# Four heads per call of value matmuls, and GpSimd selects in place of mask matmuls

## The chip, the cores and the metric

One Trainium2 chip, one core of it. The metric is the device time of one execution in microseconds (us); lower is better. The kernel before has a median of 1239.45 us over three runs (1235.69, 1239.61, 1239.45).

## What is computed

The input is x of shape (4, 512, 128): a batch of 4 sequences of 512 tokens. Four residual blocks follow one another, all in float32:

```
x = x + attention_1(layernorm(x))   # latent keys and values, 16 heads of size 64, causal
x = x + block_2(layernorm(x))       # causal attention, 16 heads of size 8, rotary; then 8 experts, top 2
x = x + attention_3(layernorm(x))   # causal attention, 16 heads of size 8
x = x + ffn(layernorm(x))           # gated feed-forward, hidden 384
```

Each attention is, for every head: scores = q k^T * scale, keys later than the query masked out, softmax over the keys, times v. block_2 contains an attention of its own (called the second here) and the experts; attention_3 is the third.

## The kernel before

The five engines run programs written by hand, and counting semaphores set the order. All three attentions are built in the same way. For each of the 4 batches the scores are computed transposed: 128 keys on the partitions, up to 512 queries along a row. A pair of heads needs 8 blocks (key tile 0 with 512 queries, tile 1 with 384, tile 2 with 256, tile 3 with 128, for each head). They fill exactly five tiles of 512 columns (`PAIR_TILES = 5`), so a batch has 40 score tiles (`ST_TILES`), and a group of four heads (`GROUP = 4`) has ten. The first 128 columns of every block are the diagonal block, the only one in which some keys are later than their query.

One step n of a batch goes: TensorE computes score tile n (`scores`), then the row maxima's scores for a tile 15 steps ahead (`max_scores`; the first 25 steps work for this batch, the rest for the next), then whatever is sprinkled in for the next batch (transposes, projections), then the value matmuls of a tile three steps back (`LAG = 3`). VectorE reduces the maxima, splits them in three bf16 pieces and hands them back, ScalarE takes the exponential of score tile n from one of two PSUM banks (`ST_BANKS = 2`), GpSimd does its part on the result, and TensorE multiplies it with the values.

**First attention** (`attention`, `values`, tiles from `pair_tile`). The matmuls run in fp32r on high and low parts. For each block TensorE issues three matmuls (L915), then a bf16 matmul of the identity with `maskTb` (L916) that adds -1e30 to the later keys of the diagonal block, then a bf16 matmul that adds the row's shift (L918). ScalarE writes the exponential twice (`exponential`): `full` (f32) and `PH` (fp32r), and the second one increments `probs`. GpSimd (`low_part`, L779) forms `PL = full - PH` and increments `low`. `values` (L939) waits for `probs`, multiplies PH with the high and low values, waits for `low`, multiplies PL. `full`, `PH` and `PL` are rings of four tiles: the exponential of tile n waits for `low` and for `pv` of tile n-4. The rows of four heads at L1713 are divided on VectorE.

**Second and third attention** (`small_attention_of`, `small_values_of`, tiles from `small_tile`). Scores are bf16 products of stacked pieces; the exponential goes once into `PS`, a ring of ten tiles. GpSimd (`only_earlier`, L789) sets the later keys of the diagonal blocks to zero in place with an affine_select and increments `causal`. The value matmuls (L953) are f32, with 32 columns of weights (8 value columns, one column of ones, padding); head h writes PSUM partitions 32*(h mod 4) to 32*(h mod 4)+31. They are issued in calls: three calls per pair of heads (`PV_GROUPS = 3`, `PV_TILES = ((0, 1), (2, 3), (4,))`), 24 calls a batch (`PV_CALLS`), each three steps behind its last tile. In a call the blocks of the two heads alternate. Each f32 matmul shows as two records in the trace.

**The relay for the next batch** in these two attentions: VectorE writes the pieces of the next queries and keys (the last one at L1848), SyncE's queue writes them to HBM (L657), waits until all have landed, and reads them back stacked into QS and KS (L665, L672). From step 25 the maxima of the next batch read those stacks.

**Start.** GpSimd's queue loads six tables (`TABLES = 6`), `maskTb` the third; VectorE, TensorE and SyncE wait for all of them.

Of the kernel before, what the change touches and what calls it, by code (L numbers as in the profile page):

```python
# [7 lines left out]
F32 = mybir.dt.float32  # L8
# [29 lines left out]
CONSTS, TABLES = 3, 6  # L38
# [15 lines left out]
PV_CALLS = HEADS // 2 * PV_GROUPS  # L54
# [46 lines left out]
PV_TILES = ((0, 1), (2, 3), (4,))  # L101


def pv_call(n):

    return PV_GROUPS * (n // PAIR_TILES) + (0, 0, 1, 1, 2)[n % PAIR_TILES]


def pv_blocks(call):

    p, k = call // PV_GROUPS, call % PV_GROUPS
    at = [[(n % PS_RING, *block) for block in small_tile(n)] for n in (PAIR_TILES * p + t for t in PV_TILES[k])]
    return [block for blocks in zip(*at) for block in blocks]


def pv_step(call):

    return PAIR_TILES * (call // PV_GROUPS) + PV_TILES[call % PV_GROUPS][-1] + LAG


def group_calls(g):

    return PV_CALLS // GROUPS * (g + 1)

# [230 lines left out]
def program(nc, x, w_down, w_upv, w_qT, w_kT, w_out, ln1g, ln1b, w_small,  # L355
            ln2g, ln2b, w_gate, w1, b1, w2, b2, c_bo, f_gate, f_up, f_down,
            ident_d, mask_d, maskT_d, cos_d, sin_d, sel_d, ksel_d, tri_d, order_d, spot_d, iota_d, out):
    with ExitStack() as ctx:
# [87 lines left out]
        maskTb = sb("maskTb", [P, P], BF16)  # L446
# [61 lines left out]
        maxima_begun = sem("maxima_begun")  # L508
        last_rows = sem("last_rows")
# [51 lines left out]
        def small_phases(tag, work, products, last_own, norms, steps, last_steps=0):  # L561
            spills = 16 * (3 * PIECES - 1)
            end = [f"y{GROUPS - 1}", "yT", "out"]
            core = dict(scores=ST_TILES, probs=ST_TILES, causal=ST_TILES, pv=PV_CALLS, y=GROUPS, inverse=GROUPS)
            starts = dict(probs=ST_BANKS, pv=2 * PV_GROUPS, y=PV_BANKS)
            stacks = {f"stack{g}": (16 * STACK_READS, 0) for g in range(GROUPS)}
            stage = Stage.first(tag, work, norms=norms, step=(steps + 3, 0), pieces=(1, 0), split=(2, 0), spilt=(spills, 0),
                                **{k: (0, starts.get(k, 0)) for k in core}, **stacks)
            batches, names = [stage], lambda own, following, tail: small_names(own, following, tail)
            for b in range(B):  # L570
                def own(n, b=b):
                    return (old_names(n) if b > 0 else []) + (last_own(n) if b == B - 1 else [])

                if b < B - 1:
                    more = dict(step=steps + 3 * GROUPS + last_steps * (b > 0), pieces=GROUPS)
                    work = small_names(own, small_following(products), ["v"])
                else:
                    more = dict(step=3 * (GROUPS - 1) + 2 * last_steps, pieces=GROUPS - 1, var=0, rstd=0, normed=0, split=0,
                                spilt=0, **{f"stack{g}": 0 for g in range(GROUPS)})
                    work = small_names(own, None, end)  # L580
                before = batches[-1]
                batches.append(before.then(1, before.work.then(1, work), **core, **more))
            return batches[0], batches[1:-1], batches[-1]
# [7 lines left out]
                                      dict(scores=ST_TILES, probs=ST_TILES, low=ST_TILES, pv=ST_TILES, y=HEADS, summed=HEADS,  # L591
# [168 lines left out]
        def _(pool):  # L760
# [6 lines left out]
            for dst, src in ((identb[:, :], ident_d), (causal[:, :], mask_d), (maskTb[:, :], maskT_d),  # L767
# [7 lines left out]

            def low_part(s, b, n):
# [5 lines left out]
            nought = pool.to_reg(0.0)  # L782

            def only_earlier(s, b, n):
# [3 lines left out]
                blocks = blocks[:, [slice(0, 1), slice(0, 1), slice(0, 4, 3), slice(0, 4, 3), slice(0, 4, 2)][n % PAIR_TILES], :]  # L788
# [77 lines left out]
        def _(pe):  # L866
# [33 lines left out]
            def scores(s, b, n, passes, tile):  # L900
# [7 lines left out]
                for h, j, c, w in tile(n):  # L908
# [464 lines left out]
        def _(act):  # L1373
# [32 lines left out]
            def small_exponential(s, b, n):  # L1406
# [3 lines left out]
                act.wait_ge(s.pv.sem, s.pv.at(b, pv_call(n) - 2 * PV_GROUPS * PS_RING // (2 * PAIR_TILES) + 1))  # L1410
# [821 lines left out]
def constants():  # L2232
# [23 lines left out]
    return dict(ident=ident, mask=mask, maskT=causal.T, cos=cos, sin=sin, sel=sel, ksel=ksel, tri=tri, order=order.astype(np.float32), spot=spot.astype(np.float32), iota=iota.astype(np.float32))  # L2256
# [51 lines left out]
```

## Time and profile before

| | |
|---|---|
| median of three runs | 1239.45 us |
| the profiled execution's own time | 1237.18 us |
| its span | 1235.4 us |
| mean granted TensorE clock | 0.921 of full speed |
| TensorE matmul busy | 1040.2 us, 84% of the span |
| VectorE busy | 879.2 us, 71% |
| ScalarE busy | 586.9 us, 48% |
| GpSimd busy | 424.2 us, 34% |

The span is the time from the first to the last instruction of the profiled execution. Busy times are averages over stages with different limits. Matmuls are pipelined: a record's duration contains its way through the array, and several overlap, so what a matmul costs is read from the start of one to the start of the next. The first attention runs from about 60 to 517 us, the second from 548 to 804, the experts from there to 948, the third attention from 977 to 1187 and the feed-forward to the end.

### The profile page before, as it was taken

The numbers are of one execution on the slowest core, as the hardware profiler recorded it, in microseconds if no ns is written. First come the engines' busy times: TensorE is split into PE (matmuls) and PEld (weight loads), VectorE is DVE, ScalarE is ACT, GpSimd is POOL, SyncE is SP. The second block draws the span as 40 slices with busy tenths as digits, with TensorE's granted clock in tenths as the row PEclk, the third lists the DMA queues.
The fourth block names the chain that finished last, engine by engine and source line by source line (L and its number), as shares of the span: only waits on it lengthen the run. The fifth ranks groups of instructions, "written<-read, shape, count | busy, mean of one in ns | idle before, by whom it ended". The sixth has DMA issues, their size and how long they took to land.

```text
span 1235.4 us, 19804 instructions
## 1 busy us (share of the span) xinstructions
PE 1040.2 (84%) x6556; PEld 670.2 (54%) x6556; DVE 879.2 (71%) x2282; ACT 586.9 (48%) x1036; POOL 424.2 (34%) x585
## 2 busy tenths in 40 slices
PE   5799989998999889778999899536921799999987
PEld 3477767776777677553444445125920345445444
DVE  3778878887788689958797978741223887887833
ACT  3367746775677466513444344514600254545542
POOL 2055415542554255502222322117136132222310
PEclk9799999999999999977989999867965698999999
DMA  5000000000000000551212130004216030314001
GB/s 140 1 1 2 1 2 0 0 0 1 0 0 0 18 1 14 122 150 42 71 35 78 41 90 25 1 10 61 58 38 157 1 93 26 87 40 108 5 3 32
DMA packets 60804, 48.00 MB, mean 39 GB/s; under 512 B 14476, under 2 KB 57136, under 8 KB 60720
## 3 DMA queue, kind: packets, MB, share of 16 engines
q1 hardware_dynamic: 57888, 42.40, 12.8%
q0 software_dynamic: 2832, 4.58, 2.3%
q8 instruction: 41, 0.67, 0.2%
q14 instruction: 43, 0.35, 0.1%
HBM read 33.76 MB, written 12.58 MB: 38 GB/s over the span
## 4 chain that ended last, share of the span: by engine, by line
PE 61%; DVE 24%; issue 9%; POOL 3%; DMA 1%; ACT 1%; SPq 0%; DVEq 0%; POOLq 0%
PE values L953 10%; PE scores L915 8%; PE work L877 7%; PE values L939 7%; PE work L886 7%; PE scores L911 5%; DVE MX L1670 4%; DVE sums L1717 3%; PE work L1064 2%; PE values L1263 2%; POOL G L824 2%; PE scores L918 2%; PE work L888 2%; DVE yT L1713 1%; DVE H L1639 1%
## 5 line engine op out<-in xcount | busy, mean ns | idle before, releaser
L779 POOL TENSOR_TENSOR PL<-full,PH 128x512 fp32r<-128x512 f32 x160 | 206.2, 1292 | 280.2 <-ACT PH L1387 280.1
L1411 ACT ACTIVATE PS<-scores 128x512 f32<-128x512 f32 x320 | 187.1, 597 | 213.9 <-PE scores L911 213.5
L789 POOL TENSOR_SCALAR_AFFINE_SELECT PS<-PS 128x256 f32<-128x256 f32 (+1 forms) x320 | 122.9, 387 | 359.6 <-ACT PS L1411 359.1
L1670 DVE TENSOR_REDUCE MX<-work 128x1 f32<-128x512 f32 (+2 forms) x384 | 179.6, 505 | 62.7 <-PE work L888 61.3
L953 PE MATMUL values<-PS,VS 128*32 128x512 f32 (+3 forms) x1024 | 180.0, 457 | 2.2 <-DVE MX L1670 2.2
L886 PE MATMUL work<-KS,QS 72*128 72x512 bf16 (+3 forms) x512 | 144.2, 323 | 43.6 <-DVE MX L1670 18.5
L1386 ACT ACTIVATE full<-scores 128x512 f32<-128x512 f32 x160 | 95.5, 597 | 135.5 <-PE scores L918 133.9
L1662 DVE CUSTOM_DVE_ANT_0 work<-work,causal 128x128 f32<-128x128 f32 (+3 forms) x256 | 120.1, 506 | 34.3 <-PE work L886 33.3
L911 PE MATMUL scores<-QS,KS 108*128 108x512 bf16 (+3 forms) x512 | 127.9, 314 | 11.3 <-DVE QS L1694 6.3
L1717 DVE RECIPROCAL sums<-sums 128x128 f32<-128x128 f32 x128 | 120.8, 944 | 0.0
L888 PE MATMUL work<-causal,identb 128*128 128x128 bf16 x512 | 103.2, 233 | 0.0
L915 PE MATMUL scores<-QH,latH 128*128 128x128 f32 (+3 forms) x256 | 95.4, 373 | 7.8 <-DVE VL L1799 6.5
L911 PEld LDWEIGHTS scores<-QS,KS 108*128 108x128 bf16 x512 | 39.0, 100 | 109.6 <-issue 48.9
L1387 ACT ACTIVATE PH<-scores 128x512 fp32r<-128x512 f32 x160 | 94.6, 591 | 0.0
L939 PE MATMUL values<-PH,VH 128*128 128x128 f32 (+3 forms) x256 | 93.0, 424 | 2.0 <-ACT yT L1403 2.0
L886 PEld LDWEIGHTS work<-KS,QS 72*128 72x128 bf16 x512 | 52.6, 103 | 75.2 <-DVE MX L1670 23.2
L915 PE MATMUL scores<-QL,latH 128*128 128x128 f32 (+3 forms) x256 | 83.7, 327 | 0.0
L915 PE MATMUL scores<-QH,latL 128*128 128x128 f32 (+3 forms) x256 | 83.4, 326 | 0.0
L953 PEld LDWEIGHTS values<-PS,VS 128*32 128x32 f32 x1024 | 44.7, 111 | 67.4 <-issue 43.1
L918 PE MATMUL scores<-MT,selb 128*128 128x128 bf16 (+3 forms) x256 | 77.6, 303 | 0.0
L939 PE MATMUL values<-PL,VH 128*128 128x128 f32 (+3 forms) x256 | 67.1, 323 | 0.0
L1793 DVE TENSOR_TENSOR QL<-work,QH 128x512 fp32r<-128x512 f32 x64 | 44.0, 687 | 31.0 <-ACT QH L1447 31.0
(209 smaller groups left out, 2045.7 us busy)
## 6 DMA issues: line engine op xcount, KB each, us to landing
QS<-q_pieces SPq DMA_DIRECT2D x96, 96.0 KB
KS<-k_pieces SPq DMA_DIRECT2D x96, 96.0 KB
k_pieces<-piece SPq DMA_DIRECT2D x40, 128.0 KB, 2.4
q_pieces<-piece SPq DMA_DIRECT2D x24, 128.0 KB, 2.4
W<-in_w SPq DMA_DIRECT2D x1, 2048.0 KB, 8.2
exp_out<-sums SPq DMA_DIRECT2D x8, 256.0 KB, 2.3
rows_home<-yT SPq DMA_DIRECT2D x4, 256.0 KB, 2.3
out<-X SPq DMA_DIRECT2D x4, 256.0 KB, 2.3
```

Source lines behind the costliest of these rows:

```text
L779: nc.gpsimd.tensor_tensor(PL[:, n % P_RING, :], full[:, n % FULL_RING, :], PH[:, n % P_RING, :].bitcast(F32), ALU.subtract).then_inc(s.low ...
L789: nc.gpsimd.affine_select(blocks, blocks, [[0, blocks.shape[1]], [1, P]], ALU.is_ge, nought, base=0, channel_multiplier=-1).then_inc(s.cau ...
L886: last = pe.matmul(bank[:, c:c + w], q(h, i * P, (i + 1) * P), k(h, 0, w), start=True, stop=added)
L888: last = pe.matmul(bank[:, c + w - P:c + w], identb[:, :], causal[:, T - P:T], start=False, stop=True)
L911: last = pe.matmul(bank[:, c:c + w], passes[0][1](h, q0, q0 + P), passes[0][0](h, q0, q0 + w), start=True, stop=True)
L915: pe.matmul(bank[:, c:c + w], key(h, q0, q0 + P), q(h, q0, q0 + w), start=k == 0, stop=False)
L939: last = pe.matmul(pv[use % PV_BANKS][0:block.shape[1], T - w:T], block, part[:, n % P_RING, c:c + w], start=first, stop=final, skip_group ...
L953: last = pe.matmul(pv[g % PV_BANKS][row:row + COLS, T - w:T], VS[:, j, h, :], PS[:, slot, c:c + w], start=j == 0, stop=j == 2, skip_group_ ...
L1411: nc.scalar.activation(PS[:, n % PS_RING, :], st[n % ST_BANKS][:, :], ACT.Exp, scale=HD_S ** -0.5).then_inc(s.probs.sem, 1)
L1662: last = v.tensor_tensor_reduce(src[:, c:c + w], src[:, c:c + w], causal[:, T - w:T], 1.0, -3e38, ALU.add, ALU.max, MX[:, g % 2, i, h % GR ...
L1670: last = v.tensor_reduce(MX[:, g % 2, i, h % GROUP:h % GROUP + 1], src[:, c:c + w], AX_X, ALU.max, negate=True)
L1717: v.reciprocal(sums[:, p % 2, tokens], sums[:, p % 2, tokens]).then_inc(s.inverse.sem, 1)
```

## The change

Two things change. In the second and third attention a group of four heads takes the place of the pair: tiles 0 to 3 of a group hold key tile 0 of the four heads, tiles 4 to 7 their key tiles 1 and 3, tiles 8 and 9 key tile 2, two heads in each. A call of value matmuls covers four, four and two tiles, and its blocks go round the four heads; there are 12 calls a batch. The ring of ten tiles now holds one group instead of two pairs, and the exponential waits for the call of one group ago. In the first attention the mask matmul is gone, with its table; GpSimd zeroes the diagonal blocks of `PH` and of `full` before it subtracts, and `values` waits for `causal` instead of `probs`.

```diff
-CONSTS, TABLES = 3, 6
+CONSTS, TABLES = 3, 5
...
-PV_CALLS = HEADS // 2 * PV_GROUPS
+PV_CALLS = GROUPS * PV_GROUPS
...
 def small_tile(n):
 
-    a, k = 2 * (n // PAIR_TILES), n % PAIR_TILES
-    return [
-        [(a, 0, 0, 512)],
-        [(a + 1, 0, 0, 512)],
-        [(a, 1, 0, 384), (a, 3, 384, 128)],
-        [(a + 1, 1, 0, 384), (a + 1, 3, 384, 128)],
-        [(a, 2, 0, 256), (a + 1, 2, 256, 256)],
-    ][k]
-
-
-PV_TILES = ((0, 1), (2, 3), (4,))
+    a, k = GROUP * (n // GROUP_TILES), n % GROUP_TILES
+    if k < GROUP:
+        return [(a + k, 0, 0, 512)]
+    if k < 2 * GROUP:
+        return [(a + k - GROUP, 1, 0, 384), (a + k - GROUP, 3, 384, 128)]
+    h = a + 2 * (k - 2 * GROUP)
+    return [(h, 2, 0, 256), (h + 1, 2, 256, 256)]
+
+
+PV_TILES = (range(0, GROUP), range(GROUP, 2 * GROUP), range(2 * GROUP, GROUP_TILES))
...
-            starts = dict(probs=ST_BANKS, pv=2 * PV_GROUPS, y=PV_BANKS)
+            starts = dict(probs=ST_BANKS, pv=PV_GROUPS, y=PV_BANKS)
...
-            for dst, src in ((identb[:, :], ident_d), (causal[:, :], mask_d), (maskTb[:, :], maskT_d),
+            for dst, src in ((identb[:, :], ident_d), (causal[:, :], mask_d), 
                              (selb[:, :, :], sel_d), (ksel[:, :, :], ksel_d), (trib[:, :], tri_d)):
...
+            def only_keys_before(tile, n):
+
+                blocks = tile.rearrange("p (k c) -> p k c", c=P)
+                blocks = blocks[:, [slice(0, 1), slice(0, 4, 3), slice(0, 1), slice(0, 4, 2), slice(0, 4, 3)][n % PAIR_TILES], :]
+                return nc.gpsimd.affine_select(blocks, blocks.bitcast(F32), [[0, blocks.shape[1]], [1, P]], ALU.is_ge, nought, base=0,
+                                               channel_multiplier=-1)
+
             def low_part(s, b, n):
 
                 pool.wait_ge(s.probs.sem, s.probs.at(b, n + 1))
+                pool.sem_inc(tiles_taken, 1)
+                high, exact = PH[:, n % P_RING, :], full[:, n % FULL_RING, :]
+                only_keys_before(high, n).then_inc(s.causal.sem, 1)
+                only_keys_before(exact, n).then_inc(s.causal.sem, 1)
+                pool.wait_ge(s.causal.sem, s.causal.at(b, 2 * n + 2))
+                pool.sem_inc(tiles_taken, 1)
                 nc.gpsimd.tensor_tensor(PL[:, n % P_RING, :], full[:, n % FULL_RING, :],
                                         PH[:, n % P_RING, :].bitcast(F32), ALU.subtract).then_inc(s.low.sem, 1)
...
-                        pe.matmul(bank[:, c:c + P], identb[:, :], maskTb[:, :], start=False, stop=False)
-
                         last = pe.matmul(bank[:, c:c + w], selb[:, h % GROUP, :], MT[:, g % 2, q0:q0 + w],
                                          start=False, stop=True)
...
-                pe.wait_ge(s.probs.sem, s.probs.at(b, n + 1))
+                pe.wait_ge(s.causal.sem, s.causal.at(b, 2 * n + 1))
...
-                pe.wait_ge(s.causal.sem, s.causal.at(b, PAIR_TILES * p + PV_TILES[k][-1] + 1))
+                pe.wait_ge(s.causal.sem, s.causal.at(b, GROUP_TILES * p + PV_TILES[k][-1] + 1))
...
-                act.wait_ge(s.pv.sem, s.pv.at(b, pv_call(n) - 2 * PV_GROUPS * PS_RING // (2 * PAIR_TILES) + 1))
+                act.wait_ge(s.pv.sem, s.pv.at(b, pv_call(n) - PV_GROUPS * PS_RING // GROUP_TILES + 1))
```

## Rows read from the trace of the kernel before

**Rows 1.** Busy shares, granted clock by slice, and the chain's shares, from the page.
```profile
PE 1040.2 (84%) x6556; PEld 670.2 (54%) x6556; DVE 879.2 (71%) x2282; ACT 586.9 (48%) x1036; POOL 424.2 (34%) x585
PEclk9799999999999999977989999867965698999999
PE 61%; DVE 24%; issue 9%; POOL 3%; DMA 1%; ACT 1%; SPq 0%; DVEq 0%; POOLq 0%
```

**Rows 2.** Busy by stretch: length, PE, PEld, DVE, ACT, POOL busy us, clock, DMA, GB/s.
```profile
60.50:181.00 120.50, 116.60 (x710) 89.45 (x709) 97.87 (x255) 76.72 (x138) 52.30 (x41) 0.98 0.01 1
421.50:517.40 95.90, 89.63 (x588) 72.05 (x588) 83.61 (x194) 62.37 (x113) 55.51 (x43) 0.98 0.17 43
517.40:548.30 30.90, 18.72 (x115) 14.38 (x116) 17.48 (x38) 0.79 (x3) 0.79 (x2) 0.67 0.63 170
612.50:674.00 61.50, 57.12 (x389) 27.80 (x390) 50.71 (x131) 27.04 (x49) 17.57 (x42) 0.94 0.21 57
1141.40:1187.00 45.60, 43.26 (x313) 20.14 (x313) 28.92 (x76) 25.68 (x47) 15.45 (x41) 1.00 0.04 12
```

**Rows 3.** The mask matmuls as a group, and on TensorE's timeline.
```profile
L916 PE MATMUL scores<-maskTb,identb 128*128 128x128 bf16 x256 | 59.5, 232 | 0.0
...
342.95 0.23 PE L916 MATMUL scores<-maskTb,identb 128*128 128x128 bf16 x1
343.01 0.38 PE L918 MATMUL scores<-MT,selb 128*128 128x512 bf16 x1
```

**Rows 4.** GpSimd's groups: busy us, mean ns, idle us before.
```profile
L779 POOL TENSOR_TENSOR PL<-full,PH 128x512 fp32r<-128x512 f32 x160 | 206.2, 1292 | 280.2 <-ACT PH L1387 280.1
L789 POOL TENSOR_SCALAR_AFFINE_SELECT PS<-PS 128x256 f32<-128x256 f32 x192 | 82.1, 429 | 187.1 <-ACT PS L1411 186.7
L789 POOL TENSOR_SCALAR_AFFINE_SELECT PS<-PS 128x128 f32<-128x128 f32 x128 | 41.3, 324 | 172.5 <-ACT PS L1411 172.4
```

**Rows 5.** ScalarE's timeline, first attention: two exponentials five steps apart.
```profile
350.96 0.60 ACT L1386 ACTIVATE full<-scores 128x512 f32<-128x512 f32 x1 [1.06 <-PE scores L918]
...
363.18 0.60 ACT L1386 ACTIVATE full<-scores 128x512 f32<-128x512 f32 x1 [1.06 <-PE scores L918]
```

**Rows 6.** One VectorE line: ns min/median/max, first and last start.
```profile
L1713 DVE TENSOR_TENSOR yT<-yT,sums x128: 274/291/1402, 87.2 to 522.6; 128x128 f32<-128x128 f32 x128
```

**Rows 7.** Pieces of the chain of waits: start us, us, what.
```profile
322.64 0.91 PE work L877 x2
...
718.73 0.98 PE values L953 x4
...
720.87 0.99 PE values L953 x8
...
722.46 0.56 PE values L953 x4
```

**Rows 8.** Busy time by stretch inside batches of the second and third attention.
```profile
580.00:592.10 12.10, 10.83 (x58) 4.52 (x58) 7.84 (x16) 4.07 (x9) 2.62 (x7) 0.72 0.58 151
612.50:642.80 30.30, 27.18 (x173) 13.01 (x173) 28.05 (x80) 12.76 (x23) 9.51 (x20) 0.94 0.05 14
642.80:653.60 10.80, 9.54 (x57) 4.02 (x58) 7.83 (x16) 4.04 (x9) 2.62 (x7) 0.84 0.57 149
653.60:669.80 16.20, 16.20 (x130) 8.39 (x129) 13.19 (x32) 8.56 (x16) 4.62 (x13) 1.00 0.20 52
1028.00:1053.80 25.80, 23.69 (x148) 12.21 (x148) 21.46 (x54) 11.36 (x21) 7.32 (x18) 0.87 0.06 17
1172.50:1184.40 11.90, 11.90 (x81) 4.33 (x81) 2.70 (x8) 8.40 (x16) 4.62 (x13) 1.00 0.01 1
```

**Rows 9.** The chain of waits through the relay to the stacks.
```profile
702.89 0.70 DVE piece L1848
...
710.62 3.03 DMA KS<-k_pieces
```

**Rows 10.** The chain of waits at the start, the mask's load.
```profile
3.21 0.54 POOL maskTb L769
```

More of the change, by code:

```diff
@@ L89, in small_tile @@
 def small_tile(n):
-    a, k = 2 * (n // PAIR_TILES), n % PAIR_TILES
-    return [
-        [(a, 0, 0, 512)],
-        [(a + 1, 0, 0, 512)],
-        [(a, 1, 0, 384), (a, 3, 384, 128)],
-        [(a + 1, 1, 0, 384), (a + 1, 3, 384, 128)],
-        [(a, 2, 0, 256), (a + 1, 2, 256, 256)],
-    ][k]
-PV_TILES = ((0, 1), (2, 3), (4,))
+    a, k = GROUP * (n // GROUP_TILES), n % GROUP_TILES
[6 more added lines that the diff above has]
+PV_TILES = (range(0, GROUP), range(GROUP, 2 * GROUP), range(2 * GROUP, GROUP_TILES))
 def pv_call(n):
-    return PV_GROUPS * (n // PAIR_TILES) + (0, 0, 1, 1, 2)[n % PAIR_TILES]
+    return PV_GROUPS * (n // GROUP_TILES) + min(n % GROUP_TILES // GROUP, PV_GROUPS - 1)
 def pv_blocks(call):
-    p, k = call // PV_GROUPS, call % PV_GROUPS
-    at = [[(n % PS_RING, *block) for block in small_tile(n)] for n in (PAIR_TILES * p + t for t in PV_TILES[k])]
+    g, k = call // PV_GROUPS, call % PV_GROUPS
+    at = [[(n % PS_RING, *block) for block in small_tile(n)] for n in (GROUP_TILES * g + t for t in PV_TILES[k])]
     return [block for blocks in zip(*at) for block in blocks]
 def pv_step(call):
-    return PAIR_TILES * (call // PV_GROUPS) + PV_TILES[call % PV_GROUPS][-1] + LAG
+    return GROUP_TILES * (call // PV_GROUPS) + PV_TILES[call % PV_GROUPS][-1] + LAG
 def group_calls(g):
-    return PV_CALLS // GROUPS * (g + 1)
+    return PV_GROUPS * (g + 1)
 def turn_step(g):
@@ L356, in program @@
             ln2g, ln2b, w_gate, w1, b1, w2, b2, c_bo, f_gate, f_up, f_down,
-            ident_d, mask_d, maskT_d, cos_d, sin_d, sel_d, ksel_d, tri_d, order_d, spot_d, iota_d, out):
+            ident_d, mask_d, cos_d, sin_d, sel_d, ksel_d, tri_d, order_d, spot_d, iota_d, out):
     with ExitStack() as ctx:
@@ L445, in program @@
         causal = sb("causal", [P, T], BF16)
-        maskTb = sb("maskTb", [P, P], BF16)
         selb = sb("selb", [P, GROUP, P], BF16)
@@ L508, in program @@
         maxima_begun = sem("maxima_begun")
+        tiles_taken = sem("tiles_taken")
         last_rows = sem("last_rows")
@@ L590, in program @@
                                       before_second, FIRST_MAXIMA + ["v", "out"],
-                                      dict(scores=ST_TILES, probs=ST_TILES, low=ST_TILES, pv=ST_TILES, y=HEADS, summed=HEADS,
+                                      dict(scores=ST_TILES, probs=ST_TILES, low=ST_TILES, causal=2 * ST_TILES, pv=ST_TILES, y=HEADS, summed=HEADS,
                                            inverse=HEADS // 2 * TILES, rows=HEADS // 2 * TILES),
@@ L787, in only_earlier @@
                 blocks = PS[:, n % PS_RING, :].rearrange("p (k c) -> p k c", c=P)
-                blocks = blocks[:, [slice(0, 1), slice(0, 1), slice(0, 4, 3), slice(0, 4, 3), slice(0, 4, 2)][n % PAIR_TILES], :]
+                blocks = blocks[:, (slice(0, 1), slice(0, 4, 3), slice(0, 4, 2))[n % GROUP_TILES // GROUP], :]
                 nc.gpsimd.affine_select(blocks, blocks, [[0, blocks.shape[1]], [1, P]], ALU.is_ge, nought, base=0,
@@ L2255, in constants @@
     iota = np.broadcast_to(r + 1, (P, P))
-    return dict(ident=ident, mask=mask, maskT=causal.T, cos=cos, sin=sin, sel=sel, ksel=ksel, tri=tri, order=order.astype(np.float32), spot=spot.astype(np.float32), iota=iota.astype(np.float32))
+    return dict(ident=ident, mask=mask, cos=cos, sin=sin, sel=sel, ksel=ksel, tri=tri, order=order.astype(np.float32), spot=spot.astype(np.float32), iota=iota.astype(np.float32))
 def kernel(**inputs):
```

2 lines of the change are left out of this document (1 added, 1 removed).

## The prediction, made before the change was run

> **What bounds the kernel now.** I read the page first, then busy time by stretch, then the chain and the timelines. The page gives TensorE 84% of the span and the chain 61% TensorE, 24% VectorE [rows 1]. By stretch this splits in two. In the first attention TensorE is busy 116.6 of 120.5 us of a batch, VectorE 97.9, ScalarE 76.7, GpSimd 52.3: TensorE sets the pace with room on all others. In a batch of the second attention it is 57.1 of 61.5 us, but VectorE is at 50.7; in the last batch of the third attention TensorE has 43.3 of 45.6 and VectorE 28.9 [rows 2]. So TensorE time taken out of the first attention should come back whole, and time taken out of the others only until VectorE is the bound. The change takes TensorE time out of both.
>
> **First attention, the mask matmuls.** 256 of them go (4 batches x 64 blocks). Their mean record is 232 ns, but the next matmul starts 0.06 us after one starts (342.95, then 343.01) [rows 3], so they cost 256 x 0.06 = 15.4 us, which is nearly 4 us a batch. Ends: 0.23 us each, 59 us, if the record were the cost, which its overlap excludes; below, some of the 0.06 may only uncover the load of the next weights, so 8 us. I take 15.4.
>
> **First attention, the selects.** They run on GpSimd; 64 tiles have one diagonal block, 96 have two, and each tile is selected twice. By the same instruction in the later attentions (324 ns for one block, 429 for two) a tile's GpSimd work grows from 1.29 us by 2 x 0.32 or 2 x 0.43 to 1.94 or 2.15, mean 2.07 [rows 4]. The new wait for its own selects and the two semaphore increments have no row; 0.1 us is my value, 0 and 0.5 us the ends (half a microsecond would be more than a whole two-block select). So 2.2 us a tile, 2.0 to 2.6. Five steps take 363.18 - 350.96 = 12.2 us where batches are quickest in the steady part, 2.44 a step [rows 5], and 0.1 less without the masks: GpSimd stays below it, narrowly. What is queued behind the new wait is only the subtraction, and for that TensorE waits in its value matmuls three steps later, some 7 us, and ScalarE four tiles later. The added 0.9 us of latency fits. Where the cover is thin is the last batch, 95.9 us for 40 tiles, 2.4 a tile with stretches below and above [rows 2]; there the queue can fall behind, and part of that batch's 4 us stays unearned. I deduct 2.5 us. First attention: -13 us, between -15 and 0.
>
> GpSimd also holds up VectorE: an SBUF to SBUF multiply of 128 columns (L1713) takes 274 ns at best and up to 1402, about one subtraction longer [rows 6]. The subtractions are as many as before, and I charge nothing, since VectorE has 22 us to spare in a batch [rows 2]. The Trainium skill (GPSIMD Engine Reference, Key points) says that GpSimd shares its SBUF interfaces with VectorE and contends with two-input VectorE instructions. By that rule the 124 us of selects would stretch such instructions too; even 10% of it, 12 us over four batches, stays within that room.
>
> **Start.** One table load of 0.54 us leaves GpSimd's queue, which is on the chain there [rows 10]: -0.5 us, or 0 if the landings are what counts.
>
> **Second and third attention, TensorE's gain.** The three calls of a pair take 0.98, 0.99 and 0.56 us in the chain, 2.53 [rows 7]. Is that two heads side by side? A single f32 product of 512 columns over the whole array (L877, two records) takes 0.91 us; a call with two heads of 512 columns takes 0.98 [rows 7]. The second head costs almost nothing, so 32-column matmuls of different column groups run at the same time. The trace never has four. If four do as two do, a group's three calls take about 2.53 where two pairs took 5.06, and 4 x 2.53 = 10.1 us leave TensorE per batch. If at most two run at a time, nothing leaves but part of the switching into and out of the calls, some 0.07 us in each (0.98 - 0.91), 12 calls a batch: 0.8 us. I take 10.1, the value nearest to the row: it says that a column group more is nearly free. The Trainium skill (TensorE: Matmul & The Clock Gate, Measured speedup vs the span model) reports 2.38x for three column tiles. By an estimate from that page, four would give about 3.2x, a call of four 512-column heads 4 x 0.91 / 3.2 = 1.14 us, and the whole change would win some 6 us less.
>
> **How much of it becomes time.** I go through a batch by stretches and give TensorE's saving (10.1 / 8 = 1.3 us per five tiles) only as far as VectorE has idle time, since its work does not change [rows 8].
> - Start of the batch to the last piece of the next batch's keys, about 18 tiles, saving up to 4.6. VectorE idles 30.3 - 28.05 = 2.3 us in the second attention, 25.8 - 21.46 = 4.3 in the third. I take 1.8 for each of the four batches of the second, 3 for three of the third, 0.5 for its first batch: 16.7 us.
> - From there to step 25. Here the relay rules: from the last piece (702.89 + 0.70) to the stacks' landing (710.62 + 3.03) it is 10.1 us, all DMA and queue time [rows 9]. The stretch is 10.8 us in the batch shown and 12.1 in the longest, so only 0.7 to 2.0 us can go, though TensorE's work shrinks by 2: a DMA wait takes the place of the value matmuls. 1.1 x 6 batches, and 1.4 in each of the two last batches, which have no relay: 9.4 us.
> - Step 25 to the last exponential: TensorE busy 16.2 of 16.2, VectorE 13.19, so 3.0 at most; 2.5 x 6. In the last batch of the third attention VectorE has 2.7 of 11.9 and ScalarE 8.4: 3.5. In the last of the second the routing on VectorE rules: 1.5. Together 20 us.
> - After the last exponential two calls remain instead of three, about 0.9 us x 8 = 7 us.
> The sum is 53 us. The stretches lean on each other (four work banks, two score banks, a call that now waits for a fourth tile's select), and a TensorE with more gaps is granted less clock, as at 517.4 to 548.3, where it was busy 18.7 of 30.9 us at 0.67 [rows 2]. For both I deduct 6: -47 us. Ends: -10 and -68 (VectorE's idle all won).
> The ring of ten tiles now holds one group. Tile n needs the call that read tile n-10, issued four to six steps before: no new wait.
>
> **Sum.** 13 + 0.5 + 47 = 60.5 us off the profiled execution's own 1237.2 gives 1176.7; the median of the three runs is 2.3 us above that execution: 1179 us.
>
> **Rivals.**
> 1. Four column groups do not run together; a call of four heads takes what two calls took. For it: the trace shows only two, and four f32 streams ask twice the data of two. Against: the second was free. The small attentions then win the switches, 0.8 x 8 = 6.4 us and at most 10: 1239 - 13.5 - 10 = 1216, rounded. Chance 0.12.
> 2. The floors of VectorE and of the relay are higher than I read them, and GpSimd eats the first attention's gain: its tile costs 2.6 us, above the 2.34 of the quickest steps. Then 0 + 35: 1204. For it: VectorE is at 28.05 of 30.3 in a third of the stretches, and the added wait is unpriced. Chance 0.15.
> 3. Slower: GpSimd becomes the bound of the first attention and lengthens it. Place: two selects and a wait ahead of every subtraction, on PH and full, where ScalarE waits for `low` four tiles on. It decides from 120.5 / 40 = 3.0 us a tile; to lose all of the other gain (47 us over 160 tiles) it takes 3.3 us, that is 2.0 us for selects and wait where the rows say 0.78 plus a wait. If a select on the fp32r tile took 1.3 us (as a subtraction does) the tile were 3.9 us, 160 x 0.9 = 144 us more, less 47: about 1336. Against: the instruction works on no more data than in `PS`. Chance 0.04.
> 4. The clock falls in the small attentions for good. TensorE's share there goes from 57.1 / 61.5 = 93% to about 47 / 54.5 = 86%, well above the 61% of the stretch at 0.67 [rows 2]; at 0.72 a stretch was busy 89% [rows 8], so dips are expected, and are in the deduction. Losing half of the 47 gives 1203. Chance 0.05.
>
> **How the numbers follow.** Forecast (1160 to 1198) 0.61; rivals 0.12, 0.15, 0.04, 0.05; 0.03 is left for below 1160. The range to hold 8 in 10 is 1160 to 1206: the forecast with rivals 2 and 4, and rival 1 left out. A measurement of this kernel can tell about 0.3%, some 4 us, from no change. Faster 0.94; within 0.3% 0.02, if rivals 1 and 2 fall together; slower 0.04.
>
> **What would show it.** Records of L953 start in fours a few ns apart, and a call of 512 columns still takes about 1 us; in pairs, rival 1. L916 is gone and a batch of the first attention takes some 117 us; GpSimd is busy about 84 us in it, with its idle time still ended by ScalarE. If ScalarE waits for GpSimd there, rival 2 or 3. In the small attentions a batch of 61.5 us takes about 55, VectorE busy over 90% of it, and TensorE waits for the DMA into KS at step 25. The prediction is wrong if that batch stays above 59 us, or if the first attention gets longer.

## The result, and the profile after

The changed kernel takes 1206.43 us (median of four runs, 1203.65 to 1215.76) against 1237.95 for the kernel before beside it: ratio 0.9764, 95% interval 0.9735 to 0.9792. The forecast was 1179 us with a range from 1160 to 1206, and the median lies just above it. The direction was right; the gain, 29 us by the ratio and 31.5 by the medians, is about half of the 60 forecast. The profiled execution took 1203.65 us, span 1201.9; against the 1237.18 of before that is 33.5 us, and all sums below are made from these two.

First the page after, in the order of [rows 1]: busy time, the granted clock by slice, the chain by engine, the chain by line.

```profile
PE 971.8 (81%) x6268; PEld 642.4 (53%) x6300; DVE 892.8 (74%) x2282; ACT 585.6 (49%) x1036; POOL 529.9 (44%) x904
PEclk9799999999999999968898987666975589999999
PE 49%; DVE 33%; issue 10%; POOL 3%; ACT 2%; DMA 1%; another core or an unknown queue 0%; DVEq 0%; ACTq 0%; POOLq 0%
PE scores L927 8%; DVE MX L1680 8%; PE work L889 7%; PE values L949 7%; PE work L898 6%; PE values L963 4%; PE scores L923 3%; PE work L1074 3%; DVE sums L1727 3%; PE values L1273 2%; POOL G L836 2%; DVE QS L1704 2%; PE scores L928 2%; DVE MX L1676 2%; DVE yT L1723 2%
```

TensorE lost 68 us of busy time, the span 34. The chain of waits says where the rest is: TensorE's part of it went from 61% of 1235.4 us (754 us) to 49% of 1201.9 (589), 165 less; VectorE's from 24% (297) to 33% (397), 100 more. The line of the change for the better is small now (L963, the value matmuls, 4%), and the maxima on VectorE (L1680) have risen to the second place of the list, 8% where they had 4% (L1670).

The largest groups of instructions show the same. First, of the kernel before, the value matmuls, the small maxima and the divides of the first attention (busy us, mean ns | idle us before them and what ended it):

```profile
L953 PE MATMUL values<-PS,VS 128*32 128x512 f32 (+3 forms) x1024 | 180.0, 457 | 2.2 <-DVE MX L1670 2.2
L1670 DVE TENSOR_REDUCE MX<-work 128x1 f32<-128x512 f32 (+2 forms) x384 | 179.6, 505 | 62.7 <-PE work L888 61.3
L1666 DVE TENSOR_REDUCE MX<-work 128x2 f32<-128x512 f32 x64 | 44.0, 688 | 10.0 <-PE work L888 9.1
L1713 DVE TENSOR_TENSOR yT<-yT,sums 128x128 f32<-128x128 f32 x128 | 54.8, 428 | 1.7
```

The same groups after, and GpSimd's of the first attention (of before, [rows 4]):

```profile
L963 PE MATMUL values<-PS,VS 128*32 128x512 f32 (+3 forms) x1024 | 99.1, 491 | 0.2
L1680 DVE TENSOR_REDUCE MX<-work 128x1 f32<-128x512 f32 (+2 forms) x384 | 177.0, 504 | 35.9 <-PE work L900 34.9
L1676 DVE TENSOR_REDUCE MX<-work 128x2 f32<-128x512 f32 x64 | 44.0, 688 | 7.0 <-PE work L900 6.1
L793 POOL TENSOR_TENSOR PL<-full,PH 128x512 fp32r<-128x512 f32 x160 | 205.7, 1286 | 29.9 <-POOL full L781 29.5
L781 POOL TENSOR_SCALAR_AFFINE_SELECT PH<-PH 128x256 fp32r<-128x256 f32 (+1 forms) x160 | 60.7, 380 | 141.8 <-ACT PH L1397 141.1
L1723 DVE TENSOR_TENSOR yT<-yT,sums 128x128 f32<-128x128 f32 x128 | 76.8, 600 | 1.7
```

The value matmuls are down by 180.0 - 99.1 = 80.9 us, which is 8 x 10.1 as priced. VectorE's idle time before its maxima, almost all of it ended by TensorE's scores, is down from 72.7 to 42.9 us. These 30 us are the size of what the small attentions won; the other 43 stayed.

By stretch, after (columns as in [rows 2]): a batch of the first attention, the last one, a whole batch of the second attention with its three parts, one of the third.

```profile
60.50:178.50 118.00, 114.17 (x638) 87.19 (x644) 100.96 (x255) 76.24 (x138) 78.84 (x121) 0.97 0.00 1
415.80:542.30 126.50, 104.71 (x628) 81.84 (x634) 105.31 (x230) 63.34 (x115) 84.17 (x124) 0.89 0.29 74
600.60:658.90 58.30, 48.69 (x388) 25.48 (x389) 50.96 (x131) 26.91 (x49) 17.37 (x42) 0.91 0.23 60
600.60:631.10 30.50, 23.25 (x165) 11.91 (x165) 28.18 (x79) 12.75 (x23) 9.48 (x21) 0.94 0.07 17
631.10:641.40 10.30, 8.90 (x61) 4.25 (x62) 7.47 (x16) 3.86 (x8) 1.84 (x6) 0.67 0.55 148
641.40:655.50 14.10, 13.14 (x126) 7.17 (x125) 12.92 (x34) 8.60 (x17) 5.49 (x15) 1.00 0.25 66
1009.80:1062.20 52.40, 45.11 (x380) 23.91 (x377) 45.94 (x112) 26.91 (x49) 15.85 (x41) 0.93 0.26 66
```

Set them beside [rows 2] and [rows 8]. The batch of 61.50 us now takes 58.30, with VectorE busy for 87% of it. Its first part has not become shorter at all (30.3, now 30.5), though TensorE has 3.9 us less to do in it; its second gave 0.5 us, at a clock of 0.67 where it was 0.84; its third gave 2.1.

Summed over all eight batches (starts of the exponentials and the ends of the pieces in both traces; in the last batch of each attention, which has no pieces to write, step 17 stands for the last piece), us:

| stretch | before | after | won | forecast | at the lower clock, before -> after |
|---|---|---|---|---|---|
| start to last key piece | 213.0 | 203.3 | 9.7 | 16.7 | 27.2 -> 31.8 |
| to step 25 | 85.4 | 87.7 | -2.3 | 9.4 | 10.2 -> 43.6 |
| to the last exponential | 139.6 | 124.3 | 15.3 | 20 | 10.2 -> 20.5 |
| to the next batch | 25.2 | 20.3 | 4.9 | 7 | 0 -> 0 |
| coupling and clock | | | | -6 | |
| small attentions | 463.3 | 435.7 | 27.6 | 47 | 47.6 -> 95.9 |
| first attention (four batches) | 486.0 | 480.3 | 5.7 | 13 | 30.2 -> 40.6 |
| start | 62.3 | 61.9 | 0.4 | 0.5 | |

"At the lower clock" is the time for which the trace has TensorE at 1.2 GHz instead of 2.4. The "small attentions" are the second and the third. The four batches of the first attention took 121.1, 119.7, 119.6 and 125.6 us before and 118.7, 116.6, 118.6 and 126.5 after, the last of them counted up to the first exponential of the second attention: it lost 0.9 us.

Last, the value calls in the chain of waits after, two of 512 columns with four heads each (start us, us, what):

```profile
635.43 1.87 PE values L963 x16
...
647.06 1.00 PE values L963 x16
649.21 0.57 PE values L963 x8
```

At full clock a call of four heads takes 1.00 us, where one of two took 0.98 and 0.99 [rows 7]: four column groups (32 columns of weights each, one head in each) run at the same time. The one at 635.43 stands in the stretch with a mean granted clock of 0.67 and takes 1.87.

### The profile page after: what moved, and what is told of

Same layout as the page of the kernel before. It is cut to its first block, busy times and chain, and to the rows that moved or that the text cites. A ratio compares the mean times of both kernels' runs of the same rounds, so it can differ in the third digit from the quotient of the medians.

```text
span 1201.9 us, 20143 instructions
## 1 busy us (share of the span) xinstructions
PE 971.8 (81%) x6268; PEld 642.4 (53%) x6300; DVE 892.8 (74%) x2282; ACT 585.6 (49%) x1036; POOL 529.9 (44%) x904
## 4 chain that ended last, share of the span: by engine, by line
PE 49%; DVE 33%; issue 10%; POOL 3%; ACT 2%; DMA 1%; another core or an unknown queue 0%; DVEq 0%; ACTq 0%; POOLq 0%
PE scores L927 8%; DVE MX L1680 8%; PE work L889 7%; PE values L949 7%; PE work L898 6%; PE values L963 4%; PE scores L923 3%; PE work L1074 3%; DVE sums L1727 3%; PE values L1273 2%; POOL G L836 2%; DVE QS L1704 2%; PE scores L928 2%; DVE MX L1676 2%; DVE yT L1723 2%
## 5 line engine op out<-in xcount | busy, mean ns | idle before, releaser
L1680 DVE TENSOR_REDUCE MX<-work 128x1 f32<-128x512 f32 (+2 forms) x384 | 177.0, 504 | 35.9 <-PE work L900 34.9
L898 PE MATMUL work<-KS,QS 72*128 72x512 bf16 (+3 forms) x512 | 151.8, 338 | 57.7 <-DVE MX L1680 24.5
L923 PE MATMUL scores<-QS,KS 108*128 108x384 bf16 (+3 forms) x512 | 134.7, 328 | 20.8 <-DVE QS L1704 15.7
L781 POOL TENSOR_SCALAR_AFFINE_SELECT PH<-PH 128x256 fp32r<-128x256 f32 (+1 forms) x160 | 60.7, 380 | 141.8 <-ACT PH L1397 141.1
L900 PE MATMUL work<-causal,identb 128*128 128x128 bf16 x512 | 107.5, 240 | 0.0
L963 PE MATMUL values<-PS,VS 128*32 128x512 f32 (+3 forms) x1024 | 99.1, 491 | 0.2
L923 PEld LDWEIGHTS scores<-QS,KS 108*128 108x128 bf16 x512 | 43.6, 103 | 84.0 <-ACT PS L1421 36.1
L1723 DVE TENSOR_TENSOR yT<-yT,sums 128x128 f32<-128x128 f32 x128 | 76.8, 600 | 1.7
L928 PE MATMUL scores<-MT,selb 128*128 128x384 bf16 (+3 forms) x224 | 67.5, 301 | 0.0
```

Source lines behind the costliest of these rows:

```text
L898: last = pe.matmul(bank[:, c:c + w], q(h, i * P, (i + 1) * P), k(h, 0, w), start=True, stop=added)
L900: last = pe.matmul(bank[:, c + w - P:c + w], identb[:, :], causal[:, T - P:T], start=False, stop=True)
L923: last = pe.matmul(bank[:, c:c + w], passes[0][1](h, q0, q0 + P), passes[0][0](h, q0, q0 + w), start=True, stop=True)
L963: last = pe.matmul(pv[g % PV_BANKS][row:row + COLS, T - w:T], VS[:, j, h, :], PS[:, slot, c:c + w], start=j == 0, stop=j == 2, skip_group_ ...
L1680: last = v.tensor_reduce(MX[:, g % 2, i, h % GROUP:h % GROUP + 1], src[:, c:c + w], AX_X, ALU.max, negate=True)
```

## Experiments

Ratios are to the kernel before, run beside each; the change itself has 0.9764. A gain in us is one less the ratio, times that kernel's median (1237.9 to 1239.3), and a 95% interval is 2 to 5 us to either side.

**1 and 2. Each half alone.** The first keeps the mask matmuls and has only the calls of four heads; the second has only the selects, with pairs.

> The four-head calls alone, first attention as in the kernel before. Theory (the two parts add up; the traces give the small attentions 27 us and the first attention 6): ratio to before 0.978, some 27 us less. Rival (the parts help or hurt each other, by the clock for instance): outside 0.973 to 0.983.

> The selects in place of the mask matmuls alone, pairs of heads as before. Theory: 6 us less, ratio 0.995. Rival, my prediction's step: 13.5 us less, ratio 0.989.

Measured: calls of four alone 0.9785 (0.9750 to 0.9821), 1212.0 us; selects alone 0.9915 (0.9887 to 0.9944), 1230.1 us. So 26.6 and 10.5 us, 37 together, and 29 in one kernel. The 8 us between them are about as much as the intervals of the three ratios allow, so the halves may hinder each other a little. The calls of four by themselves give little more than half of the 47 forecast, and GpSimd's work in the first attention plays no part in that.

**3 and 4. What the selects cost.** The third leaves the masking of the first attention out altogether:

```diff
-                        pe.matmul(bank[:, c:c + P], identb[:, :], maskTb[:, :], start=False, stop=False)
```

The fourth has pairs, the mask matmuls and the selects as well, so that the selects cost and nothing pays for them.

> The kernel before without its mask matmuls and without any select: later keys are not masked in the first attention, so that part of the computation is left out. This is TensorE's half of the edit alone. Theory (the matmuls were worth what I priced, GpSimd takes half of it back): 13 to 15 us less, ratio 0.988. Rival (TensorE's time did not come back even without selects, through the clock or the batch ends): 6 us less, ratio 0.995, as with the selects.

> The kernel before with the two selects, the added wait and increments, and the mask matmuls kept too. This is GpSimd's half of the edit alone. Theory: it costs 7 to 9 us, ratio 1.006, lost at the batch ends where VectorE is held up and in the last batch. Rival (hidden work, as predicted but for 2.5 us): 0 to 2.5 us more, ratio 1.000 to 1.002.

Measured: 0.9888 (0.9857 to 0.9918) without any masking, so the matmuls are worth 13.9 us; the forecast took 15.4. With both, 1.0046 (1.0027 to 1.0065): the selects cost 5.7 us where the masks stay, and 13.9 - 10.5 = 3.4 where they are gone. The divides show a likely way, here in the trace of the kernel with both and then of the one with neither:

```profile
L1727 DVE TENSOR_TENSOR yT<-yT,sums 128x128 f32<-128x128 f32 x128 | 86.6, 677 | 1.7
```

```profile
L1712 DVE TENSOR_TENSOR yT<-yT,sums 128x128 f32<-128x128 f32 x128 | 52.7, 412 | 1.7
```

GpSimd's added work lengthens one and the same VectorE instruction: 412 and 428 ns on average without it, 600 in the changed kernel and in run 2, 677 with the masks kept. By the Trainium skill (GPSIMD Engine Reference, Key points) GpSimd shares its SBUF interfaces with VectorE and contends with instructions of two SBUF inputs: the traces agree, with these numbers. In the changed kernel that is 76.8 - 54.8 = 22 us over the four batches, in each of which VectorE had as much to spare.

The place of the loss is another matter. The profiled execution of run 3 has no selects at all; its first three batches took 117.8, 116.5 and 116.3 us, 3.2 to 3.3 less than before, and the last one 127.8 instead of 125.6, with 34 us at the lower clock where it had been 24. So a last batch that wins nothing does not need GpSimd's work; it goes with more time at the lower clock.

**5 and 6. Is it the clock?** Time at the lower clock doubled in the small attentions, which could be the cause of the missing gain or follow from it. Matmuls with a zero operand keep TensorE busy and change nothing in the output: one of 384 columns in each step of both small attentions (5); three in each of the first 20 steps of the second attention's batches, and in the steps from 25 on of its last batch (6). They stand right behind the scores, and so ahead of the maxima's scores that VectorE waits for.

```diff
+                    fill(s, n, 1)
...
+                for _ in range(count):
+                    pe.matmul(pv[g % PV_BANKS][:, 0:384], nil[:, :], causal[:, 0:384], start=k < GROUP, stop=k < GROUP,
+                              skip_group_check=True)
```

> The changed kernel with one extra matmul in every step of the second and third attention, right after the scores: zeros times zeros, 384 bf16 columns (0.16 us at full clock), into the values' bank of the group that is open; 40 a batch, 6.4 us of TensorE work. Theory (what is missing went to the granted clock, which stood at half for 96 us of the small attentions where it had been 48 before): the half-clock time falls back below 60 us and the kernel is no slower than the changed one, ratio 0.965 to 0.978. Rival (VectorE and the round trips to it set the pace, the clock is harmless): 0 to 6 us more a batch, ratio 0.985 to 1.0.

> As the one before, but the extra matmuls stand only where TensorE idles most: three in each of the first 20 steps of the four batches of the second attention, and in steps 25 to 39 of its last batch, none elsewhere. Clock theory: the second attention loses its half-clock windows and 5 to 12 us, ratio 0.966 to 0.974. Rival (VectorE): second attention 0 to 10 us longer, ratio 0.978 to 0.985.

Measured: 0.9895 (0.9858 to 0.9932) and 0.9846 (0.9804 to 0.9889), both slower than the change without them. Busy time of the sixth in a batch of the second attention, and of its part from the last piece to step 25:

```profile
606.50:666.90 60.40, 54.66 (x446) 30.13 (x445) 50.98 (x130) 27.12 (x49) 17.29 (x42) 0.97 0.21 58
637.80:646.20 8.40, 6.39 (x61) 3.39 (x61) 7.49 (x16) 4.00 (x9) 1.98 (x6) 1.00 0.49 140
```

and TensorE's waits for the stacks behind step 25 in this batch, the one before it and the one after it (us in total, times, longest):

```profile
PE work L900 <- DMA KS<-k_pieces: 2.0, 1, 2.0
```

```profile
PE work L900 <- DMA KS<-k_pieces: 3.4, 1, 3.4
```

```profile
PE work L900 <- DMA KS<-k_pieces: 1.9, 1, 1.9
```

The second stretch, at full clock, takes 8.4 us instead of 10.3, and then TensorE waits 2.0 us for the stacks, which it does in no batch of the changed kernel. Over the three batches the stretch is 6.5 us shorter and the waits behind it are 7.3 us: here a full clock wins nothing, since the relay's 10.1 us [rows 9] stand right behind it. The kernel before had such a wait once:

```profile
PE work L886 <- DMA KS<-k_pieces: 0.9, 1, 0.9
```

The third attention is different. Its stretch from the last piece to step 25 in the first two batches, in the changed kernel and then in run 5:

```profile
979.50:992.30 12.80, 10.31 (x71) 4.87 (x72) 9.44 (x23) 5.04 (x10) 2.39 (x7) 0.73 0.54 144
1032.90:1044.70 11.80, 8.81 (x71) 4.32 (x72) 9.35 (x23) 5.00 (x10) 2.39 (x7) 0.86 0.60 150
```

```profile
985.40:996.30 10.90, 8.39 (x77) 4.45 (x76) 9.16 (x23) 5.07 (x10) 2.39 (x7) 1.00 0.57 153
1040.40:1051.20 10.80, 8.14 (x75) 4.39 (x76) 9.10 (x22) 4.87 (x9) 2.39 (x7) 1.00 0.57 146
```

At full clock it is 1.9 and 1.0 us shorter, though run 5 has more matmuls in it, and no wait for the stacks follows. There the clock does cost.

In both runs the time at the lower clock in the small attentions fell from 96 us to 58, and both are slower all the same; but the batch with the added matmuls takes 60.4 us against 58.3 at a higher mean clock (0.97 against 0.91), so they cost time of their own, and the two runs give no price for the clock over the whole kernel. What it can have cost at most is worked out from the two traces below.

**7 and 11. Less work on VectorE, after and before.** Both take the maxima of the small attentions over half of the columns (the diff shows one of the two forms) and leave the other half out (no candidate, since the shift is then no bound of the scores). Seven does it to the changed kernel, eleven to the kernel before.

```diff
-                        last = v.tensor_reduce(MX[:, g % 2, i, h % GROUP:h % GROUP + 1], src[:, c:c + w], AX_X,
+                        last = v.tensor_reduce(MX[:, g % 2, i, h % GROUP:h % GROUP + 1], src[:, c:c + w // 2], AX_X,
```

> The changed kernel, but the row maxima of the second and third attention are taken over the first half of each block's columns only, so the maxima of the other half are left out: some 12 us less VectorE work in a batch, TensorE's work unchanged. Theory VectorE (its serial work is the pace in the small attentions): 5 us or more less in a batch, 35 to 50 us in all, ratio 0.935 to 0.95. Theory clock: TensorE at half clock is the pace in good part, 10 to 20 us less, ratio about 0.965.

> The kernel before (two heads a call, mask matmuls), with the maxima of the second and third attention taken over half of the columns; the other half is left out. It tells how far VectorE already paced the small attentions before the change. On the changed kernel the same cut brought 33 us (0.976 to 0.950). If TensorE set the pace before (as the prediction took it: 57.12 of 61.5 us busy in a batch), the cut is worth 12 us or less here: ratio 0.990-1.0. Rival: VectorE and TensorE paced it together, each step waiting for the other, already before; then the cut is worth 20 us or more: ratio 0.984 or less.

Measured: 0.9496 (0.9459 to 0.9532), 1173.2 us, and 0.9818 (0.9782 to 0.9853), 1214.9 us. Eleven went against the theory that I had carried from the prediction, that TensorE set the pace before, and that gave 12 us or less: 20 us or more was its rival's figure, and it is 22.6 (18 to 27). The batch of the second attention that took 61.50 us before, in this kernel:

```profile
611.40:669.50 58.10, 54.12 (x389) 27.28 (x390) 40.68 (x131) 26.96 (x49) 17.37 (x42) 1.00 0.22 60
```

Ten us of VectorE's work gone and 3.4 us won, in a batch in which TensorE had been busy for 93% of the time and still is. And the maxima of the two kernels, before and then after the change: now VectorE idles 125 and 82 us ahead of them (in all batches).

```profile
L1670 DVE TENSOR_REDUCE MX<-work 128x1 f32<-128x256 f32 (+2 forms) x384 | 114.7, 330 | 110.6 <-PE work L888 105.4
L1666 DVE TENSOR_REDUCE MX<-work 128x2 f32<-128x256 f32 x64 | 27.0, 422 | 14.1 <-PE work L888 12.9
```

```profile
L1680 DVE TENSOR_REDUCE MX<-work 128x1 f32<-128x256 f32 (+2 forms) x384 | 113.9, 330 | 68.0 <-PE work L900 63.9
L1676 DVE TENSOR_REDUCE MX<-work 128x2 f32<-128x256 f32 x64 | 27.1, 423 | 14.0 <-PE work L900 13.1
```

**8 and 12. Less work on TensorE, after.** Eight computes only the last 128 columns of every value block and leaves the others out. Twelve leaves out the mask matmuls behind the scores of the small maxima, so that the shift is an upper bound of each row's maximum.

```diff
-                    last = pe.matmul(pv[g % PV_BANKS][row:row + COLS, T - w:T], VS[:, j, h, :], PS[:, slot, c:c + w],
+                    last = pe.matmul(pv[g % PV_BANKS][row:row + COLS, T - P:T], VS[:, j, h, :], PS[:, slot, c + w - P:c + w],
```

```diff
-                    if not added:
-                        last = pe.matmul(bank[:, c + w - P:c + w], identb[:, :], causal[:, T - P:T], start=False, stop=True)
```

> The changed kernel, but each value matmul of the second and third attention covers only the last 128 columns of its block, so most of the weighted sums are left out: 5 to 6 us less TensorE work in a batch, everything else unchanged. Theory (TensorE's work no longer sets the pace there): 0 to 10 us less in all, or even more time if the clock falls further, ratio 0.968 to 0.98. Rival (TensorE still sets it): 30 to 45 us less, ratio 0.945.

> The changed kernel with the 512 mask matmuls behind the maxima's scores left out (line 900, 128 columns each); each row's shift is then the maximum over all keys of its blocks, an upper bound of the masked maximum, instead of that maximum. By the 0.06 us that such a matmul adds where the next one follows, 512 x 0.06 = 31 us leave TensorE. If TensorE's load away from the maxima is what returns (the narrow value matmuls gave back about a tenth of 43 us), 3 to 5 us come off: ratio 0.972-0.974 at most a few thousandths below 0.976. If the round trip between TensorE's scores and VectorE's maxima paces the small attentions, these matmuls stand inside it (VectorE's waits before its maxima, 43 us in all, end on this line), and a third or more returns, 10 to 20 us: ratio 0.960-0.969.

Measured: 0.9700 (0.9665 to 0.9736), 1200.2 us, and 0.9734 (0.9709 to 0.9760), 1204.5 us: 8 and 4 us beyond the change, of which the batches of the profiled executions show 3.5 and 5.5; neither can be told from the other, and twelve hardly from the change. In both the time at the lower clock in the small attentions rose further, from 96 us to 152 in run 8 and to 109 in run 12, so some of what was taken away may have been paid for there. The matmuls that twelve leaves out stand between VectorE and the scores that it waits for, so that a theory of round trips gave them 10 us or more; the low figure, that of plain load, was the right one. VectorE's wait ahead of the maxima hardly moved in run 12 (35.9, now 33.7):

```profile
L1677 DVE TENSOR_REDUCE MX<-work 128x1 f32<-128x512 f32 (+2 forms) x384 | 177.1, 503 | 33.7 <-PE work L897 32.5
```

**9 and 10. A candidate: the copy of the turned rows on ScalarE.** ScalarE is busy less than half of a batch. Nine moves the 1.23 us copy into `QS`, once a group, from VectorE to it; ten cuts it into two instructions with an exponential between them.

```diff
+                last = nc.scalar.activation(QS[SHIFT_ROW:SHIFTED, first:first + heads, :],
+                                            rows.to_broadcast([SHIFTED - SHIFT_ROW, heads, T]), ACT.Copy)
...
-                        if g < GROUPS and n % GROUP_TILES == GROUP_TILES - 3:
+                        if s.high is not None and g < GROUPS and n % GROUP_TILES == GROUP_TILES - 3:
                             turned(s, b, f"turn{g}", g)
```

> The changed kernel with one operation moved: in the second and third attention the copy of the turned rows into QS (one a group, 1.23 us on VectorE) is made by ScalarE, at the same step of the loop, instead of VectorE. If VectorE sets the pace in the small attentions (it is busy 50.96 of 58.30 us in a batch), about 4 x 1.23 = 4.9 us of its work in each of 8 batches goes; at the share of VectorE's removed work that the half-maxima run gave back, the ratio to the kernel before falls from 0.976 to about 0.950-0.967. Rival: the copy delays ScalarE's exponentials by its own 1.2 us or more at the one step where TensorE waits for these rows anyway, and the latency of the turn, not VectorE's load, is what counts: ratio stays 0.972-0.982.

> As the run before it, with the copy cut into two instructions of two heads each, in two consecutive steps of ScalarE, so that an exponential goes between them. If what counts is VectorE's freed time alone, the ratio is within 0.004 of the single copy; if what counts is how long the exponentials are held up, it is lower by 0.004 or more; if the latency of the whole copy counts, it is higher by as much.

Measured: 0.9886 (0.9856 to 0.9916) and 0.9943 (0.9922 to 0.9965). Both are slower than the change, by 15 and 22 us. Nine lies outside of both theories' figures. Ten is 0.0057 above nine, which is what was expected if the latency of the whole copy counts and not how long one exponential is held up. The copy on ScalarE between 600 and 700 us of run 9, and VectorE's in the changed kernel:

```profile
L1447 ACT ACTIVATE QS<-work 12x2048 bf16<-12x2048 bf16 x6 | 11.2, 1869 | 1.3 <-PE work L909 1.2
```

```profile
L1704 DVE COPY QS<-work 12x2048 bf16<-12x2048 bf16 x32 | 39.3, 1230 | 2.6 <-PE work L909 1.7
```

and the third part of a batch of the second attention, 14.10 us in the changed kernel:

```profile
651.40:669.90 18.50, 16.16 (x144) 8.48 (x144) 12.81 (x35) 12.22 (x19) 5.23 (x14) 0.91 0.21 57
```

The copy takes 1.87 us there instead of 1.23, and waits for the turn at the head of ScalarE's queue while exponentials stand behind it. A batch is nearly as long as before the change (61.1 us) with VectorE busy for 46.0 us of it, 5 less than in the changed kernel. So VectorE's load alone does not explain the kernel either: the arrival of the turned rows, or the exponentials behind the copy, is a path of its own. How much of the 15 us is the longer copy, how much the wait ahead of it and how much the exponentials behind it was not told apart.

## Why the prediction missed

What the runs say of the small attentions, with the busy time taken from an engine and the time that eight batches gave back for it:

| taken away | from | us off the engine | won in the batches | share | at the lower clock, before -> after |
|---|---|---|---|---|---|
| calls of four heads, on the kernel before | TensorE | 180.0 - 99.1 = 80.9 | 27.6 | 34% | 48 -> 96 |
| half of the maxima, on the kernel before | VectorE | 223.6 - 141.7 = 81.9 | 21.1 | 26% | 48 -> 27 |
| half of the maxima, on the changed kernel | VectorE | 221.0 - 141.0 = 80.0 | 31.6 | 40% | 96 -> 72 |
| value columns but the last 128 of a block, on the changed kernel | TensorE | 99.1 - 56.1 = 43.0 | 3.5 | 8% | 96 -> 152 |
| masks of the maxima, on the changed kernel | TensorE | 31 by the forecast's 0.06 us | 5.5 | 18% | 96 -> 109 |

Before the change the two engines already paced the batches together: of 80 us from either a quarter to a third came back. After it VectorE's 80 us are worth more and TensorE's next 43 almost nothing. The last column is a caution: work taken from VectorE went with less time at the lower clock, work taken from TensorE with more, so part of the difference between the two engines may be the clock's, and that VectorE leads at an equal clock is not shown. A share of 93% busy had looked like one engine that sets the pace, with idle time on the other to be collected. The results fit a chain that goes back and forth between the two, and that finds another way as soon as one side is shortened.

How much of the shortfall can be the clock's follows from the two traces. The stretches up to the last exponential are 24, three in each batch. In 14 of them the changed kernel has no more time at the lower clock than the kernel before: the forecast gave them 33.6 us and they won 26.6. The ends of the batches, all at full clock, won 4.9 of 7. In the other 10 the forecast was 12.5 us and they lost 3.9. Of the 25.5 us missing before the deduction, 9 therefore cannot be put down to more time at the lower clock; 16.4 is the most that can, and in the second attention the relay would have kept part of it (runs 5 and 6).

Step by step:
- **What bounds the kernel.** For the first attention right. For the second and third "TensorE time comes back until VectorE is the bound" missed: VectorE's work was in the way already before the change (run 11: 22.6 us back where 12 or less was expected).
- **TensorE's gain, 10.1 us a batch.** Right: 80.9 / 8 = 10.1, and 1.00 us a call. The estimate by the Trainium skill (TensorE: Matmul & The Clock Gate, Measured speedup vs the span model), 1.14 us for such a call, was too high; the measurement decides: four column groups cost 0.01 to 0.02 us more than two. Rival 1 fell.
- **How much of it becomes time: this step failed**, with 53 us before the deduction of 6, where 27.6 came. Its terms: *start to last key piece*, 16.7 forecast, 9.7 measured. The forecast gave each batch of the second attention 1.8 of VectorE's 2.3 idle us; the batch shown gave none, and VectorE's idle time in it is 2.3 us as before. *To step 25*, 9.4 forecast, -2.3 measured, the largest miss, 11.7 us. In the three relay batches of the second attention the relay's 10.1 us were read rightly: the stretches now take 10.5, 10.3 and 10.9, and run 6 shows that a full clock gets no further. But the third of these took 9.25 before, with 0.9 of waiting behind it, and had nothing to give of the 1.1 forecast. Elsewhere TensorE's work fell, and with it the clock: 43.6 us at the lower level in this stretch of all eight batches, where it had been 10.2. The third attention's three relay batches lost 2.5 us together, and in two of them run 5 gives 2.9 back at full clock. *To the last exponential*, 20 forecast, 15.3 measured. *After it*, 7 and 4.9: 0.8 a batch as forecast (0.9), but in six batches, not eight; what follows the last one of the third attention ends 0.4 us sooner. The deduction of 6 should have been 25.
- **Mask matmuls, 15.4.** 13.9 by run 3. **Selects, 2.5.** 3.4 by runs 2 and 3, 5.7 by run 4. Their durations were right (380 ns on average for `PH`); what was charged at nothing, the hold-up of VectorE's divides, is 22 us on VectorE, and a likely source of the rest, though it was not measured by itself. The last batch earned nothing, as was feared, but by run 3 it loses without any select too. The first attention won 10.5 us by itself (run 2); in the profiled pair it is 5.7, of 13 forecast, in an execution with 10.4 us more at the lower clock.
- **Rivals.** The second came nearest: 0 + 35 at 1204, its first half by another route than it names (not VectorE's floor alone but the clock too), its second half not at all (GpSimd costs 3 to 6 us there, not 13). That its time is so near is partly luck: 0 + 35 stands against 5.7 + 27.6 in the profiled pair. The third fell: GpSimd is busy 78.84 of 118.00 us. The fourth named the clock as the cause; it can have at most 16 of the 25 us.
- **What would show it.** TensorE did not wait for the DMA into KS in any batch. The batch at 58.3 us came out above the expected 55 but under the 59 that had been named as the limit, and VectorE at 87%, under the expected 90: the threshold was set too loosely to tell.

Of the 27 us by which the profiled execution missed the sum (60.5 forecast, 33.5 measured), 19.4 lie in the small attentions (47 less 27.6) and 7.3 in the first.

## What to carry to other kernels

Where two engines hand each other small tiles, a busy share of 93% on one is no sign that the other's idle time can be collected: ask what half of the work gone from *each* engine would give, and measure it before counting on more. Here it was 34% of what was taken from TensorE and 26% from VectorE. A chain of waits whose shares are 61% and 24%, with the two engines alternating in it, may be the place to see this beforehand; no run here tests that. Taking work from TensorE also leaves it emptier: price at 1.2 GHz the stretches in which it already waits for others, and look whether a transfer stands right behind them, since a faster clock then wins nothing.

## What the hardware showed that was not expected

- Four f32 value matmuls in four column groups of 32 columns cost what two do: 1.00 us a call of four 512-column heads, 0.98 to 0.99 for two.
- The granted clock fell with the saving. TensorE's busy time went down by 68 us, and its time at 1.2 GHz in the small attentions rose from 48 to 96 us, and to 152 with still less work (run 8); a value call took 1.87 us there. Zero matmuls (446 records in a batch for 388) brought the granted clock of a batch from 0.91 to 0.97, and the batch from 58.3 us to 60.4.
- A copy of 12 partitions by 2048 bf16 elements from PSUM takes 1.87 us on ScalarE and 1.23 on VectorE.
